# Window attention in pairs of windows: scores by quarter tiles, bias added by VectorE, division after the values

## The chip, the cores and the metric

The kernel runs on all 8 cores of one Trainium2 chip. Each core works alone on one image and one half of the output channels, without collectives. The metric is the device time in microseconds of the slowest core. The times before are 167.29, 167.42 and 167.74 us, with a median of 167.42 us.

## The reference

Four layers follow one another, each `x = x + layer(group_norm(x))` on x of shape (4, 32, 64, 64). The change touches the first one, shifted-window attention, and no other:

```python
x = jnp.roll(x, (-4, -4), axis=(2, 3))
qkv = jnp.einsum('bchw,oc->bohw', x, qkv_w)            # 3 x 4 heads x 8 channels
# 8x8 windows of 64 tokens, 64 windows per image
attn = jnp.einsum('wnqd,wnkd->wnqk', q, k) * 8 ** -0.5
attn = attn + bias[None]                               # per head, from bias_table
attn = attn + mask                                     # -100 between zones, in windows of the last row or column
attn = softmax(attn, axis=-1)
out = jnp.einsum('wnqk,wnkd->wnqd', attn, v)           # back to pixels
out = jnp.einsum('bchw,oc->bohw', out, proj_w) + proj_b
```

After it come an analog-style 3x3 convolution, an up-and-down filter layer and a deformable convolution.

## The kernel before

A core holds its image as 128 partitions: 4 quarters of 16 rows by 32 channels. Each quarter has 2 rows of 8 windows, so that one step n (0 to 15) treats 4 windows at once, one in each quarter. The scores of a step are 4 quarters x 4 heads x 64 x 64 numbers: a tile of 128x512 in PSUM.

**Front.** VectorE takes statistics of xw (L412) and spreads them (`place_stats`, L147). TensorE sums over the quarters (L163), after `keep_warm` matmuls (L188) that compute nothing. VectorE and ScalarE make mean, root and shift (L168 to L182). ScalarE normalises (L500), and TensorE projects keys and queries in two halves of 4 windows (L612). The score matmul (L655) has a contraction of 128: 64 partitions hold channels of two quarters, and the other 64 hold an identity on the left (`LQ`, written by GpSimd at L311) and the relative-position bias on the right (`RK`, loaded by 8 DMAs at L325). So it adds the bias itself, in fp32. Keys and queries have to be spread over heads and quarters by masks (L363, L419, L512, L520), on GpSimd, VectorE and ScalarE. Windows at an edge take a second, bf16, matmul with the zone mask (L658); in the second row of windows every step has at least one.

**A step.** TensorE writes S. VectorE takes the maximum over the keys (L437) and subtracts it (L442). ScalarE takes the exponential (L535). VectorE sums over the keys (L447) and inverts (L452). GpSimd multiplies (L368; VectorE the last one, L477). TensorE transposes four 128x128 blocks (L668), ScalarE copies them to SBUF (L540), and TensorE multiplies with the values (L678: four matmuls with 32 output rows, one for each head's group, that write different partitions). ScalarE copies the result per 4 windows (L547). `project_out` (L695) and `add_rows` (L457) end a row of windows.

**Order.** Each engine has its order written out by hand. TensorE in step n: transposes(n-3), values(n-5), scores(n+2), with the second row's projections among them. VectorE in step n: maximum(n), total(n-2), subtract(n), invert(n-2). S, D and PT have two buffers and E has 8. After the last step come the projections, `add_rows`, `statistics` (L461) and `place_stats` for the next layer's norm, which starts that layer.

```python
    maximum(n, w)
    if before:
        total(n - 2, w - 2)
    subtract(n, w)
    if before:
        invert(n - 2, w - 2)
```

Of the kernel before, what the change touches and what calls it, by code (L numbers as in the profile page):

```python
# [9 lines left out]
ALU = mybir.AluOpType  # L10
ACT = mybir.ActivationFunctionType
AX_X = mybir.AxisListType.X
# [20 lines left out]
NZONE = 2 + 4  # L33
# [118 lines left out]
class Norm:  # L152
# [12 lines left out]
    def vector(self, nc, dve, bank):  # L165
# [49 lines left out]
def attention_layer(nc, d, keep):  # L215
# [3 lines left out]
    with ExitStack() as ctx:  # L219
# [8 lines left out]
        qmask, head_mask = keep["qmask"], keep["head_mask"]  # L228

        zones_in, zone_keys_in = mem.sb("zones_in", [NZONE, P]), mem.sb("zone_keys_in", [NZONE, 3, NH * TOK])  # L230
        zones, zone_keys = mem.sb("zones", [P, P], BF16), mem.sb("zone_keys", [P, 3, NH * TOK], BF16)
        one = mem.sb("one", [P, 3])
        norm = Norm(mem, keep, 0)
        R, Ks = [mem.sb(f"R{u}", [P, NW, TOK]) for u in range(2)], mem.sb("Ks", [P, CH])


        LQ = [[mem.sb(f"LQ{u}{p}", [P, NW, 2, TOK]) for p in range(2)] for u in range(2)]
        RK = [[mem.sb(f"RK{u}{p}", [P, NW, NH * TOK]) for p in range(2)] for u in range(2)]
        Vm = [mem.sb(f"Vm{u}", [P, NW, P]) for u in range(2)]
        D = [mem.sb(f"D{i}", [P, CH]) for i in range(2)]  # L240
        E = [mem.sb(f"E{i}", [P, CH]) for i in range(NW)]
        mx, den, inv = ([mem.sb(f"{n}{i}", [P, 8]) for i in range(2)] for n in ("mx", "den", "inv"))
        PT = [mem.sb(f"PT{i}", [P, 4, P]) for i in range(2)]
        On = mem.sb("On", [P, NW, 2, TOK])

        S = [mem.bank(f"S{i}", [P, CH]) for i in range(2)]
        T = [mem.bank(f"T{i}", [P, 4, P]) for i in range(2)]
        O = [mem.bank(f"O{i}", [P, CH]) for i in range(2)]
        A, Bk = mem.bank("A", [P, CH]), mem.bank("Bk", [P, CH])

        names = ("warm_set w_loaded v_loaded wp_loaded ones_set channel_sums channel_ready id_ready masks_zero masks_set zones_loaded bn0 r_ready q_done k_done q_copied k_copied "
# [1470 lines left out]
```

## Time and profile before

| | before |
|---|---|
| median of 3 runs | 167.42 us |
| the profiled execution's own time | 165.87 us |
| its span (slowest core, core 5) | 164.1 us |
| spans of the 8 cores | 163.0 to 164.1 us |
| busy: PE, DVE, ACT, POOL | 146.1, 119.0, 83.7, 38.8 us |
| first maximum of a score tile | at 14.62 us |
| statistics placed for the second layer | at 56.77 us, for 0.23 us |

PE is the matmul engine, PEld its weight loads, DVE VectorE, ACT ScalarE, POOL GpSimd. An fp32 matmul stands as two records, a transpose as one. Records of PE overlap: the time from one start to the next is what one costs in a run of them, and the duration holds the way through the array and to PSUM as well. VectorE's records overlap too, by about 0.08 us, where the next one doesn't wait for the one before.

### The profile page before, as it was taken

The page shows a single profiled execution, that of the slowest core. Times are in us where ns is not written, and L with a number is a line of the kernel's source. Part 1 is how long each engine was busy: PE and PEld are TensorE (multiplying, and loading weights), DVE is VectorE, ACT ScalarE, POOL GpSimd, SP SyncE. Part 2 cuts the span into 40 slices and gives each one's busy share as a digit, 9 for nine tenths or more (in the row PEclk, how much of TensorE's full clock was granted, in tenths as well). Part 3 has the DMA queues.
Part 4 walks back from the last instruction along what each step waited for, and adds up shares of the span by engine and source line. Part 5 has one row for each costly group of instructions (what it writes and reads, how often), then busy time and mean ns, then how long its engine had stood idle before and what let it go on. Part 6 is the DMA issues. An engine that isn't in the chain of part 4 may idle for free. (4 is left out here: it accounts for less than half of the span.)

```text
span 164.1 us, 3724 instructions; the slowest of 8 cores (163.0 to 164.1 us)
## 1 busy us (share of the span) xinstructions
PE 146.1 (89%) x1477; PEld 93.7 (57%) x1477; DVE 119.0 (73%) x263; ACT 83.7 (51%) x177; POOL 38.8 (24%) x53
## 2 busy tenths in 40 slices
PE   7799987799999897999998999999987999999630
PEld 7677654677765893533576666767784322324430
DVE  6649998679996578484696366444578999978563
ACT  3059999986765546522384734533009664550001
POOL 7827279455567000130000000000000000036000
PEclk9999999999999999999999999999999999999995
DMA  5899920000000000000000000000000104350001
GB/s 143 223 229 224 251 83 6 0 2 4 0 0 0 4 0 0 4 6 0 6 0 0 0 4 0 4 0 2 4 0 11 25 0 58 39 35 0 6 0 64
DMA packets 5770, 5.89 MB, mean 36 GB/s; under 512 B 1260, under 2 KB 5042, under 8 KB 5752
## 3 DMA queue, kind: packets, MB, share of 16 engines
q1 hardware_dynamic: 5752, 5.65, 16.0%
q8 instruction: 12, 0.20, 0.5%
q14 instruction: 6, 0.05, 0.1%
HBM read 4.73 MB, written 0.26 MB: 30 GB/s over the span
## 5 line engine op out<-in xcount | busy, mean ns | idle before, releaser
L655 PE MATMUL S<-RK,LQ 128*128 128x256 f32 x64 | 17.9, 401 | 1.5 <-DVE D L442 1.3
L368 POOL TENSOR_TENSOR E<-E,inv 128x512 f32<-128x512 f32 x15 | 15.6, 1041 | 14.2 <-DVE inv L452 14.1
L1253 POOL TENSOR_TENSOR sums<-sums,lifted 128x512 f32<-128x512 f32 x1 | 1.3, 1285 | 74.6 <-DVE lifted L1334 74.6
L1090 ACT ACTIVATE z<-pair,bias 128x138 f32<-128x138 f32 x32 | 9.4, 377 | 13.4 <-PE pair L1129 13.3
L932 PE MATMUL pair<-xs,w1s 96*32 96x256 f32 (+1 forms) x216 | 15.9, 451 | 0.3 <-DVE xs L821 0.3
L655 PEld LDWEIGHTS S<-RK,LQ 128*128 128x128 f32 x64 | 10.9, 192 | 6.3 <-issue 3.7
L1046 DVE COPY g<-pair 74x512 f32<-74x512 f32 x8 | 5.5, 687 | 11.9 <-PE pair L1149 11.9
L437 DVE TENSOR_REDUCE mx<-S 128x8 f32<-128x512 f32 x16 | 10.8, 678 | 2.9 <-PE S L658 2.5
L932 PEld LDWEIGHTS pair<-xs,w1s 96*32 96x32 f32 x216 | 6.9, 110 | 9.2 <-issue 5.4
L535 ACT ACTIVATE E<-D 128x512 f32<-128x512 f32 x16 | 10.0, 627 | 3.0 <-DVE D L442 2.9
L1148 PE MATMUL pair<-dm,z 128*74 128x64 f32 x128 | 11.3, 235 | 0.0
L188 PE MATMUL pair<-ident 128*128 128x128 f32 x86 | 11.2, 281 | 0.0
L447 DVE TENSOR_REDUCE den<-E 128x8 f32<-128x512 f32 x16 | 10.7, 672 | 0.5 <-ACT E L535 0.5
L442 DVE TENSOR_TENSOR D<-S,mx 128x512 f32<-128x512 f32 x16 | 10.9, 682 | 0.1
L668 PE MATMUL T<-ident,E 128*128 128x128 f32 x64 | 9.8, 276 | 1.2 <-ACT PT L540 0.7
L1148 PEld LDWEIGHTS pair<-dm,z 128*74 128x74 f32 x128 | 9.8, 146 | 1.9 <-issue 1.7
L540 ACT ACTIVATE PT<-T 128x512 f32<-128x512 f32 x16 | 9.5, 596 | 2.3 <-PE O L678 1.5
L188 PEld LDWEIGHTS pair<-ident 128*128 128x128 f32 x86 | 10.1, 192 | 0.9 <-issue 0.8
L182 ACT ACTIVATE root<-mv,eps 128x1 f32<-128x1 f32 x4 | 1.2, 294 | 18.1 <-DVE mv L168 18.1
L668 PEld LDWEIGHTS T<-ident,E 128*128 128x128 f32 x64 | 7.3, 141 | 4.2 <-issue 2.0
L913 ACT ACTIVATE tg<-pair,magic 128x256 f32<-128x256 f32 (+1 forms) x9 | 4.9, 545 | 9.1 <-PE pair L932 8.9
L363 POOL TENSOR_TENSOR RK<-Ks,consts 64x256 f32<-64x256 f32 (+1 forms) x11 | 8.4, 780 | 4.2 <-ACT Ks L508 4.2
(206 smaller groups left out, 305.1 us busy)
## 6 DMA issues: line engine op xcount, KB each, us to landing
RK<-in_biasr SPq DMA_DIRECT2D x8, 256.0 KB, 5.5
xw<-in_xw SPq DMA_DIRECT2D x2, 256.0 KB, 3.4
x<-in_x SPq DMA_DIRECT2D x1, 512.0 KB, 9.1
spread_y<-head_tanh SPq DMA_DIRECT2D x1, 256.0 KB
own_mask<-head_sig SPq DMA_DIRECT2D x8, 32.0 KB, 3.3
out<-y SPq DMA_DIRECT2D x2, 128.0 KB, 1.8
w3p<-in_w3p SPq DMA_DIRECT2D x1, 192.0 KB
w3m<-in_w3m SPq DMA_DIRECT2D x1, 192.0 KB
```

The costliest lines, as they stand in the source:

```text
L188: nc.tensor.matmul(bank[:, 0:P], operand, operand, start=True, stop=True)
L368: nc.gpsimd.tensor_tensor(per_group(E[i % NW]), per_group(E[i % NW]), spread_out(inv[i % 2]), ALU.mult)\
L437: nc.vector.tensor_reduce(mx[i % 2][:, :], per_group(S[i % 2]), AX_X, ALU.max).then_inc(s["mx_ready"], 1)
L442: nc.vector.tensor_tensor(per_group(D[i % 2]), per_group(S[i % 2]), spread_out(mx[i % 2]), ALU.subtract)\
L447: nc.vector.tensor_reduce(den[i % 2][:, :], per_group(E[i % NW]), AX_X, ALU.add).then_inc(s["den_ready"], 1)
L535: nc.scalar.activation(E[i % NW][:, :], D[i % 2][:, :], ACT.Exp).then_inc(s["e_ready"], 1)
L540: nc.scalar.activation(PT[i % 2][:, :, :], T[i % 2][:, :, :], ACT.Copy).then_inc(s["t_copied"], 1)
L655: last = nc.tensor.matmul(bank, LQ[r][p][:, w, :, :].rearrange("p b q -> p (b q)"), RK[r][p][:, w, :], start=True, stop=mask is None)
L668: last = nc.tensor.transpose(T[i % 2][:, g, :], E[i % NW][:, P * g:P * g + P], ident[:, :])
L932: last = nc.tensor.matmul(acc[half][g][C * b:C * b + C, columns], wts[:, 3 * g + row, :], xs[:, b, rows.start + row:rows.stop + row, :].re ...
L1090: nc.scalar.activation(dst, src, ACT.Prelu, bias=bias, alpha=SLOPE).then_inc(s["z_ready"], 1)
L1148: nc.tensor.matmul(sums[:, H * own:H * (own + 1)], z[c % 2][k][:, a, at], dm[:, :], start=own == 0, stop=False)
```

## The change

One step j (0 to 7) now treats two windows of each quarter. The constants are `NPAIR = 8`, `DEEP = 3` (buffers of X, the scores in SBUF), `LAST = 7`, `SHARED = range(0)` (so `copy_scores` and `add_shared` never run). S is now two banks for each of its two buffers; O and V are one bank each. The parts:

- Scores: 8 matmuls for each pair, with 32 rows by 64 columns each, by the quarter's own 32 channels. No identity, bias or zone rows.
- VectorE adds bias and mask from a table in SBUF while it takes the scores from PSUM, then takes the maximum. GpSimd subtracts it (VectorE in the first and last pair, which go window by window).
- No sum over the keys and no multiplication of E: the transposed exponentials are multiplied with the values and with `same_head`, a 0/1 matrix, which gives the sums in 64 columns. VectorE takes the reciprocal of 128 columns (two windows) and multiplies 256 columns (`divide`).
- Loads: one of the bias (128 KB) and one of the masks (384 KB) take the place of eight of the bias, and of two of the zones. GpSimd adds the three masked tables.
- Front: the first row is normalised and projected in parts of 2, 2 and 4 windows, the second by GpSimd; `warm_in` is set over 512 columns; 13 and 6 warming matmuls in place of 10 and 4.

Cut to its core:

```diff
@@ class Norm, def vector(self, nc, dve, bank, shifted=True)
-        dve.wait_ge(self.steps, 2)
-        nc.vector.scalar_tensor_tensor(self.shift[:, :], self.m[:, 0:1], -1.0, self.rstd[:, :], ALU.mult, ALU.mult)\
-            .then_inc(self.steps, 1)
+        if shifted:
...
+        FRONT = [range(0, 2), range(2, 4), range(4, NW)]
+        OUT = [[range(0, 4), range(4, NW)], [range(0, 4), range(4, NW - 1), range(NW - 1, NW)]]
+        OUT_BANKS = [[V[:, :]] * 2, [S[0][:, 0, :], S[0][:, 1, :], S[1][:, 0, :]]]
...
+        def pieces_of(j):
+            return (0, 1) if j in (0, LAST) else (None,)
...
@@ sync
+            sp.dma_start(table[:, 0, :], d["biasr"]).then_inc(s["bias_loaded"], 16)
             sp.dma_start(wqk[:, :], d["wqk"]).then_inc(s["w_loaded"], 16)
-            sp.dma_start(zones_in[:, :], d["zones"]).then_inc(s["zones_loaded"], 16)
-            sp.dma_start(zone_keys_in[:, :, :], d["zone_keys"]).then_inc(s["zones_loaded"], 16)
-            move_bias(0, 0)
             sp.dma_start(wv[:, :], d["wv"]).then_inc(s["v_loaded"], 16)
-            move_bias(0, 1)
+            sp.dma_start(masks[:, :, :], d["masks"]).then_inc(s["masks_loaded"], 16)
...
@@ gpsimd
+            pool.wait_ge(norm.steps, 2)
+            nc.gpsimd.tensor_scalar(R[1][:, :, :].rearrange("p w q -> p (w q)"), xw[:, 1, :], norm.m[:, 0:1], norm.rstd[:, 0:1],
+                                    ALU.subtract, ALU.mult).then_inc(s["r_pool"], 1)
...
+            for i in range(NVARIANT - 1):
+                nc.gpsimd.tensor_tensor(table[:, i + 1, :], masks[:, i, :], table[:, 0, :], ALU.add).then_inc(s["table_ready"], 1)
...
+            for h in range(NH):
+                spread(FRONT[2], h)
...
+            for j in range(1, LAST):
+                pool.wait_ge(s["mx_ready"], pieces_through(j, 1))
+                nc.gpsimd.tensor_tensor(groups(X[j % DEEP]), groups(X[j % DEEP]), spread_out(mx[j % DEEP]), ALU.subtract).then_inc(s["d_pool"], 1)
...
@@ vector
+            norm.vector(nc, dve, O, shifted=False)
+            dve.wait_ge(norm.steps, 2)
+            for windows in FRONT[0:2]:
+                norm.vector_apply(nc, R[0][:, windows.start:windows.stop, :].rearrange("p w q -> p (w q)"),
+                                  xw[:, 0, TOK * windows.start:TOK * windows.stop]).then_inc(s["r_dve"], 1)
...
+            for i, windows in enumerate(FRONT[0:2]):
+                dve.wait_ge(s["k_done"], i + 1)
+                for h in range(NH):
+                    dst, keys, only = keys_for(bank_windows(KEY_BANKS[i], windows), 0, windows, h)
+                    nc.vector.tensor_scalar(dst, keys, only, None, ALU.mult).then_inc(s["k_spread"], 1)
+            def add_bias(j, w):
...
+                dve.wait_ge(s["s_done"], j + 1)
+                after(dve, s["t_done"], 2 * (j - DEEP + 1))
+                dst, src, bias = by_window(X[j % DEEP], w), by_window(S[j % 2], w), bias_of(j, w)
...
+                nc.vector.tensor_tensor(dst, src, bias, ALU.add).then_inc(s["added"], 1)
+            def divide(j, w, count):
...
+                nc.vector.reciprocal(inverse, total).then_inc(s["inv_ready"], 1)
+                dve.wait_ge(s["inv_ready"], count)
...
+                nc.vector.tensor_tensor(dst, value, spread, ALU.mult).then_inc(s["normed"], 1)
...
+            for j in range(LAST):
+                for w in pieces_of(j):
+                    add_bias(j, w)
+                    maximum(j, w)
+                    if j == 0:
+                        subtract(j, w)
+                if j == 1:
+                    dve.wait_ge(s["q_done"], len(FRONT) + 1)
+                    nc.vector.tensor_scalar(LQ[1][:, :, :], bank_windows(V, range(NW)), SCALE, None, ALU.mult).then_inc(s["q_row"], 1)
+                if j >= 3:
+                    divide(j - 3, None, j - 2)
+                if j == 3:
...
+                    for odd, i in VALUE_PIECES:
+                        nc.vector.tensor_copy(*value_piece(1, odd, i)).then_inc(s["v_dve"], 1)
+            for w in range(2):
+                add_bias(LAST, w)
+                maximum(LAST, w)
+                subtract(LAST, w)
+                divide(LAST - 3 + w, None, LAST - 2 + w)
             dve.wait_ge(x_loaded, 16)
             dve.wait_ge(s["proj_done"], 2)
+            add_rows(0, 0)
+            statistics(0, SHIFT, WS, NADD)
+            divide(LAST - 1, None, LAST)
+            dve.wait_ge(s["proj_done"], 3)
+            add_rows(1, 0)
+            for w in range(2):
+                divide(LAST, w, LAST + 1 + w)
+            for i in range(1, 3):
                 dve.wait_ge(s["proj_done"], 3 + i)
+                add_rows(1, i)
...
@@ scalar: per pair the exponential(s), then copy_t(j, 0) and copy_t(j, 1)
+                if j == 0:
+                    copy_keys(1, range(NW), V, len(FRONT) + 1)
...
@@ tensor
+            def scores(j):
...
+                if j >= 2:
+                    pe.wait_ge(s["added"], pieces_through(j - 2, 1))
...
+                for w in range(2):
+                    for quarter in range(NQ):
+                        part, half, b = slice(C * quarter, C * quarter + C), quarter // 2, quarter % 2
+                        last = nc.tensor.matmul(S[j % 2][TOK * b:TOK * b + TOK, half, NH * TOK * w:NH * TOK * (w + 1)], LQ[r][part, first + w, :],
+                                                RK[r][part, first + w, :, :].rearrange("p h k -> p (h k)"), start=True, stop=True)
...
+            def values(j, w):
...
+                after(pe, s["normed"], j)
...
+                    nc.tensor.matmul(sums[part, 0, :], Vm[r][:, first + w, part], PT[j % 2][w][:, g, :], start=True, stop=True)
+                for b in range(2):
+                    for g in range(4):
...
+                        last = nc.tensor.matmul(sums[part, 1, 0:TOK], same_head[:, b, :], PT[j % 2][w][:, g, TOK * b:TOK * b + TOK],
+                                                start=b == 0, stop=b == 1)
...
+                project(0, windows, wk, KEY_BANKS[i], s["k_done"])
+                project(0, windows, wq, QUERY_BANKS[i], s["q_done"])
+                if i == 1:
+                    scores(0)
...
+            for j in range(NPAIR):
+                if j + 2 < NPAIR:
+                    scores(j + 2)
...
+                for w in range(2):
+                    transposes(j, w)
+                if j == 0:
+                    pe.wait_ge(s["k_copied"], 2)
+                    project(1, range(NW), wq, V, s["q_done"])
+                if j == 1:
+                    pe.wait_ge(s["q_row"], 1)
+                    project_v(1)
+                if j == 4:
+                    project_out(0, 0, 2)
+                if j == LAST - 1:
+                    project_out(0, 1, 4)
+                if j > 0:
+                    for w in range(2):
+                        values(j - 1, w)
+            project_out(1, 0, LAST - 1)
+            for w in range(2):
+                values(LAST, w)
+            project_out(1, 1, LAST + 1)
+            project_out(1, 2, LAST + 2)
```

## Rows read from the trace of the kernel before

**Rows 1.** Spans of two cores; span and mean granted TensorE clock.
```profile
core 1: 163.0 us, clock 0.991
core 5: 164.1 us, clock 0.989
```

**Rows 2.** Timeline, core 5, 20 to 43 us: start, us, engine, line, operation.
```profile
21.03 0.64 DVE L437 TENSOR_REDUCE mx<-S 128x8 f32<-128x512 f32 x1
22.88 0.64 DVE L437 TENSOR_REDUCE mx<-S 128x8 f32<-128x512 f32 x1
...
40.39 1.13 PE L655 MATMUL S<-RK,LQ 128*128 128x256 f32 x4
...
41.35 0.27 PE L658 MATMUL S<-zone_keys,zones 128*128 128x256 bf16 x1
41.46 0.60 PE L668 MATMUL T<-ident,E 128*128 128x128 f32 x4
...
41.99 0.43 PE L678 MATMUL O<-PT,Vm 128*32 128x128 f32 x8
...
42.35 1.13 PE L655 MATMUL S<-RK,LQ 128*128 128x256 f32 x4
```

**Rows 3.** Timeline, core 5, the front.
```profile
2.35 4.31 POOL L311 COPY LQ<-ident 64x1024 f32<-64x1024 f32 x4
...
5.95 0.77 DVE L147 TENSOR_TENSOR placed<-stats,consts 128x48 f32<-128x48 f32 x1
...
9.41 1.19 PE L612 MATMUL Bk<-R,wqk 128*128 128x256 f32 x2
...
14.62 0.69 DVE L437 TENSOR_REDUCE mx<-S 128x8 f32<-128x512 f32 x1 [0.26 <-PE S L655]
```

**Rows 4.** Timeline, core 1, the front.
```profile
8.04 0.16 DVE L170 RECIPROCAL rstd<-root 128x1 f32<-128x1 f32 x1 [0.36 <-ACT root L182]
...
9.18 0.67 PE L612 MATMUL Bk<-R,wqk 128*128 128x256 f32 x2 [0.96 <-ACT R L500]
```

**Rows 5.** Groups by shape, VectorE: count, busy us, mean ns, idle before.
```profile
L442 DVE TENSOR_TENSOR D<-S,mx 128x512 f32<-128x512 f32 x16 | 10.9, 682 | 0.1
...
L447 DVE TENSOR_REDUCE den<-E 128x8 f32<-128x512 f32 x16 | 10.7, 672 | 0.5 <-ACT E L535 0.5
...
L1303 DVE TENSOR_TENSOR xdiff<-xs 128x2992 f32<-128x2992 f32 x1 | 3.3, 3275 | 0.1
L452 DVE RECIPROCAL inv<-den 128x8 f32<-128x8 f32 x16 | 3.1, 194 | 0.1
...
L477 DVE TENSOR_TENSOR E<-E,inv 128x512 f32<-128x512 f32 x1 | 1.1, 1057 | 0.0
...
L170 DVE RECIPROCAL rstd<-root 128x1 f32<-128x1 f32 x4 | 0.7, 163 | 1.4 <-ACT root L182 1.4
```

**Rows 6.** Timeline, core 5, matmuls of later layers.
```profile
62.40 1.91 PE L923 MATMUL pair<-pad,ident 32*32 32x384 f32 x48 [0.60 <-DVE pad L858]
...
92.92 0.74 PE L1148 MATMUL pair<-dm,z 128*74 128x64 f32 x8
```

**Rows 7.** Groups by shape, ScalarE and GpSimd.
```profile
L535 ACT ACTIVATE E<-D 128x512 f32<-128x512 f32 x16 | 10.0, 627 | 3.0 <-DVE D L442 2.9
L540 ACT ACTIVATE PT<-T 128x512 f32<-128x512 f32 x16 | 9.5, 596 | 2.3 <-PE O L678 1.5 <-PE T L668 0.7
...
L368 POOL TENSOR_TENSOR E<-E,inv 128x512 f32<-128x512 f32 x15 | 15.6, 1041 | 14.2 <-DVE inv L452 14.1
L363 POOL TENSOR_TENSOR RK<-Ks,consts 64x256 f32<-64x256 f32 x7 | 4.2, 635 | 4.0 <-ACT Ks L508 4.0
```

**Rows 8.** Page, DMA issues: line, operation, count, KB each, us to landing.
```profile
RK<-in_biasr SPq DMA_DIRECT2D x8, 256.0 KB, 5.5
```

**Rows 9.** Timeline, core 5, the end of the layer.
```profile
46.90 0.68 DVE L442 TENSOR_TENSOR D<-S,mx 128x512 f32<-128x512 f32 x1
...
55.33 0.75 DVE L457 TENSOR_TENSOR x<-O,x 128x96 f32<-128x96 f32 x6 [0.41 <-PE O L695]
...
56.77 0.23 DVE L147 TENSOR_TENSOR placed<-stats,consts 128x72 f32<-128x72 f32 x1
```

More of the change, by code:

```diff
@@ L32 @@
 NROW = RQ // WS
-NZONE = 2 + 4
+NPAIR = NROW * NW // 2
+NVARIANT = 4
+DEEP = 3
 TOK = WS * WS
@@ L292, in residual_pieces @@
                 rows = x[:, first:first + SHIFT, :]
-                out = out_bank(r, windows)[:, CH // 2 * half:CH // 2 * (half + 1)].rearrange("p (w y x) -> p w y x", w=NW, y=SHIFT)
-            last = min(windows.stop, NW - 1)
-            whole = rows[:, :, SHIFT + WS * windows.start:SHIFT + WS * last].rearrange("p y (w x) -> p w y x", x=WS)
-            pieces = [(whole, out[:, windows.start:last])]
+                out = bank[:, CH // 2 * half:CH // 2 * (half + 1)].rearrange("p (w y x) -> p w y x", w=NW, y=SHIFT)
+            last, pieces = min(windows.stop, NW - 1), []
+            if windows.start < last:
+                whole = rows[:, :, SHIFT + WS * windows.start:SHIFT + WS * last].rearrange("p y (w x) -> p w y x", x=WS)
+                pieces += [(whole, out[:, windows.start:last])]
             if windows.stop == NW:
@@ new lines, in pieces_through, with sums_of, keys_for, bank_windows @@
+        def pieces_through(j, w):
+            return j + 2 if w is None else (j > 0) * (j + 1) + 1 + w if j in (0, LAST) else j + 2
+        def sums_of(j, w):
+            bank, half = (V, 0) if j == LAST and w == 1 else (O, w)
+            return bank[:, 2 * P * half:2 * P * (half + 1)].rearrange("p (k q) -> p k q", k=2)
+        def keys_for(bank, r, windows, h):
+            return RK[r][:, windows.start:windows.stop, h, :], bank, head_mask[:, h:h + 1]
+        def bank_windows(bank, windows):
+            return bank[:, TOK * windows.start:TOK * windows.stop].rearrange("p (w q) -> p w q", q=TOK)
@@ L377, in _, with spread @@
[L377 to L387 removed]
+            def spread(windows, h):
+                dst, keys, only = keys_for(Ks[0][:, windows.start:windows.stop, :], 0, windows, h)
+                nc.gpsimd.tensor_tensor(dst, keys, only.rearrange("p (o i) -> p o i", o=1).broadcast_to([P, len(windows), TOK]), ALU.mult)\
+                    .then_inc(s["spread"], 1)
@@ L455, in add_rows @@
+            def add_rows(r, i):
                 for half in range(r + 1):
-                    for dst, src in residual_pieces(r, half, windows):
+                    for dst, src in residual_pieces(r, half, i):
                         nc.vector.tensor_tensor(dst, src, dst, ALU.add).then_inc(s["x_added"], 1)
@@ new lines, in copy_keys, with spread_keys @@
+            def copy_keys(r, windows, bank, done):
+                act.wait_ge(s["k_done"], done)
+                nc.scalar.activation(Ks[r][:, windows.start:windows.stop, :], bank_windows(bank, windows), ACT.Copy).then_inc(s["k_copied"], 1)
+            def spread_keys(h):
+                dst, keys, only = keys_for(Ks[1][:, :, :], 1, range(NW), h)
+                act.wait_ge(s["k_copied"], 2)
+                nc.scalar.activation(dst, keys, ACT.Identity, scale=only).then_inc(s["k_act"], 1)
```

557 lines of the change are left out of this document (223 added, 334 removed).

## The prediction, made before the change was run

> **What bounds the kernel now.** I read the cores first: the slowest, core 5, spans 164.1 us and core 1 spans 163.0 [rows 1]. The change ends with the first layer, so I cut the timeline of core 5 at the row that places the next layer's statistics, 56.77 + 0.23 = 57.0 us [rows 9]. What comes behind it stays as it is and starts earlier. The first maximum starts at 14.62 [rows 3] and the last subtraction ends at 46.90 + 0.68 = 47.6. So the layer has a front of 14.6, sixteen steps in 33.0 and an end of 9.4 us.
>
> In the first row of windows VectorE sets the pace: maximum to maximum is 22.88 - 21.03 = 1.85 us, with three instructions of 0.60 and a reciprocal between them. In the second row TensorE does: scores start at 40.39 and 42.35, 1.96 apart, made up of 0.96 scores, 0.11 zone mask, 0.53 transposes and 0.36 values, back to back [rows 2]. Both engines are nearly full, so a gain there has to relieve both.
>
> In the front, the same two records of projection take 1.19 us on core 5 and 0.67 on core 1 [rows 3, 4]: TensorE runs at half pace on core 5, and most of the 1.1 us between the two cores is that.
>
> **Cost of a pair on VectorE.** Between 512 and 2,992 columns a two-input operation grows by (3.275 - 0.682) / 2480 = 1.05 ns a column, so 1,024 columns take 1.22 us; a reduction has the same size at 512 (0.672) and I take 1.22 for it as well [rows 5]. The maximum waits for the addition before it (0.03), and what doesn't wait overlaps by 0.08: addition 1.25, maximum 1.14. The reciprocal is the price that decides. It takes 163 ns for 1 column and 194 for 8 [rows 5], or 4.4 ns a column, against 1.05 for everything else. If all of the 31 ns is slope, 128 columns take 0.163 + 127 x 0.0044 = 0.72; if it is a fixed part, 0.163 + 0.13 = 0.29. I take 0.72, as its own rows give it, and keep 0.29. The product over 256 columns from PSUM is 0.41 by the same slope, 0.34 with overlap. So `divide` costs 0.72 + 0.03 + 0.34 = 1.08 and a pair 1.25 + 1.14 + 1.08 = 3.47 us, against 2 x 1.85 = 3.7 and 2 x 1.96 = 3.9 now.
>
> **Cost of a pair on TensorE.** A 256-column record costs (0.96 / 4) 0.21 to 0.24. Twelve 32x32 matmuls of 384 columns and twelve of 448, 48 records, took 1.91 us together [rows 6]; one after another they would take over 16, so tiles in different rows and columns of the array run side by side. The four 32x64 score matmuls of a window then cost 2 records of 0.213, and a pair 4 x 0.213 + 0.03 to start + 0.09 to change tile shape (what the transposes lose ahead of the values: 0.53 against 4 x 0.11 [rows 2]) = 0.97. Transposes: 8 x 0.109 + 0.09 = 0.96. Values: two records of 0.107 and 0.134 for a window, 0.24. Sums: four groups of records with 64 columns; such a record costs about 0.067 (eight took 0.74, which holds one full latency of about 0.26 [rows 6]), 0.27 a window. With the change of shape, 2 x 0.51 + 0.09 = 1.1. A pair costs 3.03, against 3.9 now: the zone mask and half of the scores go, and the sums come.
>
> **The others.** GpSimd grows by (1041 - 635) / 256 = 1.6 ns a column: 1,024 columns take 1.85 [rows 7]. The exponential lies between 0.63 and 1.25 for 1,024; I take 1.1, as the start-up is paid once. ScalarE then has 1.1 + 2 x 0.6 = 2.3. Neither bounds a pair of 3.47. The latency of a pair, from its scores to its transposes, is 0.97 + 0.2 + 1.25 + 1.22 + 1.9 + 1.15 = 6.7, under the 2 x 3.47 + 0.97 that two steps of lead give. The eight bias loads of 256 KB [rows 8] leave for 512 KB; nothing is seen waiting for them, so they count nothing.
>
> **Where an engine blocks another.** VectorE's tiny `placed` starts at 5.95 and ends at 6.72, and GpSimd's copies run from 2.35 to 6.66 [rows 3]. It takes 0.23 in the last of [rows 9]. L477, VectorE with two SBUF inputs, takes 1.06 at 512 columns beside GpSimd, where L442 with one input in PSUM takes 0.68 [rows 5]. So such an operation waits for GpSimd's to end. The copies are gone, which gives the front 0.2 net of the longer `warm_in`. But the subtractions of the first pair have both inputs in SBUF, beside GpSimd's normalising, tables and spreads: I charge 0.4 each. In the last pair GpSimd's 1.85 began 2.5 us before VectorE's subtraction and are over.
>
> The Trainium skill, "SBUF — State Buffer", section "Who interferes with whom", says that a VectorE instruction with two SBUF inputs contends with a GpSimd one that reads SBUF, as a lock; the trace agrees, with 5.95 to 6.72 against 6.66. The sum would not change by it.
>
> **The sum, as VectorE's clock.** Statistics placed at 6.5; root and reciprocal done 1.5 later (core 1: 8.04 + 0.16 [rows 4]), 8.0. Two windows normalised 0.3, projected at full pace 0.43 + 0.2, four spreads of 128 columns 0.27 each: 9.9. Scores 0.9 + 0.2: first addition at **11.0**, 3.6 earlier. The thirteen warming matmuls end later than the ten did, which favours full pace on core 5 as well.
> - Pair 0, in halves: 2 x (3 x 0.71 + 0.4) = 5.0, to 16.0.
> - Pair 1: 2.4, then the queries of row two, which wait for exponential, transposes, key copy and projection (0.7 + 0.6 + 0.1 + 0.85 + 0.2 behind 16.0) and take 0.7: 19.15. This wait is new.
> - Pair 2: 2.4, to 21.55. Pair 3: 2.4, to 23.95; its `divide(0)` waits for the values of pair 0, which stand behind maximum(1) 18.4 + 1.9 + 1.15 + 0.96 + value projection 0.9 + 1.1 + 0.2 = 24.65: 25.75. Four value copies of 0.34: 27.1.
> - Pairs 4, 5, 6 at 3.47: 37.5.
> - Pair 7 in halves with a `divide` each: 2 x (2.13 + 1.08) = 6.4, to 44.0.
> - End: residual and statistics of row one 1.5, divide(6) 1.1, one residual 0.5, values(7) behind it (0.8 until read), two half divides 0.7 each, projection 0.8, residuals 0.5, statistics 0.75, placed 0.25: **51.2**.
>
> 57.0 - 51.2 = 5.8 us. Of the profiled execution, 165.87 - 5.8 = 160.1; that one lies 1.55 under the median of the runs, so the median goes from 167.42 to **161.6 us**. Some 3.6 are gained in the front, 1.4 in the pairs and 0.8 at the end.
>
> **Rivals.**
> - *The reciprocal is cheap* (0.29 for 128 columns). A pair on VectorE falls to 3.04, level with TensorE's 3.03. By the same walk pair 7 starts at 36.45 and ends at 42.1, and the layer ends at 49.05: 7.95 gained, 159.5 us. Against it: the 31 ns between 1 and 8 columns.
> - *Two of four score tiles at a time.* Quarters 0 and 1 lie in different rows of the array but write the same PSUM bank, on different partitions; in the 32x32 rows the tiles of different rows had banks of their own, so the trace doesn't show this case. Scores then cost 1.8 a pair, and TensorE 3.9. The same walk gives 46.2 in place of 44.0: 163.8 us. The Trainium skill, "TensorEngine Tiling (Array Packing)", section "Gotcha 1: PSUM Pressure", says that row tiles cannot access one bank at the same time; by that rule this is the case that comes.
> - *Half pace somewhere inside.* TensorE waits some 2 us in the first two pairs. If it then runs one pair at half pace, as core 5 did in its front, that pair takes 6.1 in place of 3.03, of which 0.4 is slack: 2.6 more, 164.2 us.
> - *The score tiles run one after another.* This is the one that ends slower: 8 matmuls of 0.43 are 3.5 us a pair, TensorE has 5.6, and walking its own order (scores(0) to 13.4, each step 5.6, the projections between) the values of pair 5 end at 57.3 in place of 42.6: 14.7 more, 176.3 us. It decides from scores of 2.3 us a pair on, where the whole gain is spent. Against it stand the 48 records in 1.91 us.
>
> **Chances.** Main case 0.60, cheap reciprocal 0.14, two at a time 0.12, half pace 0.06, one after another 0.04, and 0.04 for waits I haven't found that take all of it. The range 159.0 to 164.8 holds the first four, with the unknown prices at their ends, apart from a half pace that lasts longer. A measurement of this kernel tells 0.3%, 0.5 us. Faster 0.92, same 0.03, slower 0.05.
>
> **What the profile after would show.** Right: the first addition near 11.0; a reciprocal of 128 columns near 0.72; additions of a pair 3.5 apart in pairs 4 to 6, with VectorE never idle; scores of a pair within 1.0; GpSimd's subtraction near 1.85; the next statistics placed near 51.2. Wrong: scores over 1.5; a wait of VectorE for scores in pairs 4 to 6; subtractions of pair 0 far over 1.1; an end over 9 us behind the last subtraction; or other layers with another length than before, which would be no part of this argument.

## The result and the profile after

The changed kernel takes 164.62 us (median of 4 runs, 164.59 to 164.99), against 167.58 (167.29 to 167.97) for the kernel before in the same measurement: a ratio of 0.983, 95% interval 0.981 to 0.985. That is 3.0 us faster. The forecast was a gain of 5.8 us and 161.6 us, so the time lies inside the range (159.0 to 164.8), near its upper end, and the gain is about half of what was worked out.

In the changed kernel's profile the cores come first (span and mean granted TensorE clock of each):

```profile
core 0: 162.2 us, clock 0.977
...
core 2: 160.9 us, clock 0.988
...
core 6: 160.9 us, clock 0.987
```

Cores 2 and 6 are 1.3 us shorter at a higher clock; the six others span 162.1 to 162.2. Before, too, cores differed by 1.1 [rows 1], but there most of the difference lay in the front. The windows of 2 us show where it lies now (busy us of PE, PEld, DVE, ACT, POOL with counts, then the granted clock, DMA share, GB/s):

```profile
core 0: us, PE busy (x) PEld busy (x) DVE busy (x) ACT busy (x) POOL busy (x), PEclk, DMA share, GB/s
20.00:22.00 2.00, 0.73 (x4) 0.73 (x5) 1.97 (x3) 1.06 (x1) 0.76 (x2) 0.87 0.00 0
22.00:24.00 2.00, 2.00 (x12) 2.00 (x11) 1.64 (x2) 1.48 (x3) 1.52 (x2) 0.50 0.00 0
24.00:26.00 2.00, 2.00 (x56) 1.68 (x59) 0.06 (x1) 1.88 (x3) 1.66 (x1) 0.78 0.00 0
...
core 2: us, PE busy (x) PEld busy (x) DVE busy (x) ACT busy (x) POOL busy (x), PEclk, DMA share, GB/s
...
22.00:24.00 2.00, 2.00 (x37) 1.88 (x39) 1.97 (x2) 1.64 (x4) 1.67 (x1) 1.00 0.00 0
24.00:26.00 2.00, 1.96 (x59) 1.28 (x49) 1.30 (x3) 1.60 (x3) 1.85 (x1) 1.00 0.00 0
```

Core 0 falls to 0.50, the 1.2 GHz level; core 2 stays at 1.00, 2.4 GHz. The timeline of TensorE on core 0 shows what that costs and what stood before it:

```profile
18.10 1.09 PE L646 MATMUL S<-RK,LQ 32*64 32x256 f32 x16
21.27 1.81 PE L655 MATMUL T<-ident,X 128*128 128x128 f32 x8 [2.07 <-ACT X L564]
22.87 1.91 PE L621 MATMUL V<-wv,R 128*128 128x128 f32 x8
```

And the same on core 2:

```profile
21.66 1.09 PE L655 MATMUL T<-ident,X 128*128 128x128 f32 x8 [2.07 <-ACT X L564]
22.59 1.06 PE L621 MATMUL V<-wv,R 128*128 128x128 f32 x8
```

Both wait 2.07 us for the exponential of pair 1. Behind it the transposes and the value projection take 1.81 + 1.91 us on core 0 and 1.09 + 1.06 on core 2, 1.57 more. The first row also shows 16 score records, four 32x64 tiles side by side, in 1.09 us.

VectorE's timeline on core 0, pair 1 to the addition of pair 4, and then single lines up to the end of the layer (45.02 is the last subtraction):

```profile
15.61 1.21 DVE L451 TENSOR_TENSOR X<-S,table 128x1024 f32<-128x1024 f32 x1
16.86 1.22 DVE L457 TENSOR_REDUCE mx<-X 128x16 f32<-128x1024 f32 x1
18.21 0.69 DVE L503 TENSOR_SCALAR LQ<-V 128x512 f32<-128x512 f32 x1
...
21.20 1.22 DVE L451 TENSOR_TENSOR X<-S,table 128x1024 f32<-128x1024 f32 x1
22.45 1.22 DVE L457 TENSOR_REDUCE mx<-X 128x16 f32<-128x1024 f32 x1
25.95 0.96 DVE L479 RECIPROCAL inv<-O 128x128 f32<-128x128 f32 x1 [2.27 <-PE O L677]
26.94 0.42 DVE L484 TENSOR_TENSOR On<-O,inv 128x256 f32<-128x256 f32 x1
27.28 1.77 DVE L510 COPY Vm<-V 64x256 f32<-64x256 f32 x4
29.08 1.23 DVE L451 TENSOR_TENSOR X<-S,table 128x1024 f32<-128x1024 f32 x1
...
32.80 1.21 DVE L451 TENSOR_TENSOR X<-S,table 128x1024 f32<-128x1024 f32 x1
...
36.50 1.21 DVE L451 TENSOR_TENSOR X<-S,table 128x1024 f32<-128x1024 f32 x1
...
40.21 0.68 DVE L451 TENSOR_TENSOR X<-S,table 128x512 f32<-128x512 f32 x1
...
45.02 0.69 DVE L461 TENSOR_TENSOR X<-X,mx 128x512 f32<-128x512 f32 x1
...
46.95 0.81 DVE L489 TENSOR_TENSOR x<-V,x 128x448 f32<-128x448 f32 x3
...
50.59 0.56 DVE L479 RECIPROCAL inv<-O 128x64 f32<-128x64 f32 x1 [0.38 <-PE O L677]
...
54.65 0.23 DVE L149 TENSOR_TENSOR placed<-stats,consts 128x72 f32<-128x72 f32 x1
```

The layer ends at 54.88 us instead of 57.0 [rows 9]; the forecast had 51.2. By the marks with which the prediction cut the layer before (14.6, 33.0 and 9.4 us), the front now takes 11.32, the pairs up to the end of the last subtraction 45.71 - 11.32 = 34.4, and the end 9.2. So the front gained 3.3 us and the pairs lost 1.4, where the prediction had the pairs gain 1.4. On core 2, where the clock holds, the pairs take 44.51 - 11.70 = 32.8: they gained nothing that counts there either. The groups by shape (count, busy us, mean ns, idle before) give the prices, VectorE first:

```profile
L457 DVE TENSOR_REDUCE mx<-X 128x16 f32<-128x1024 f32 x6 | 7.3, 1220 | 0.2
L451 DVE TENSOR_TENSOR X<-S,table 128x1024 f32<-128x1024 f32 x6 | 7.3, 1216 | 0.0
L479 DVE RECIPROCAL inv<-O 128x128 f32<-128x128 f32 x7 | 6.6, 949 | 2.3 <-PE O L677 2.3
L484 DVE TENSOR_TENSOR On<-O,inv 128x256 f32<-128x256 f32 x7 | 3.0, 424 | 0.2
L461 DVE TENSOR_TENSOR X<-X,mx 128x512 f32<-128x512 f32 x4 | 3.0, 740 | 0.1
...
L510 DVE COPY Vm<-V 64x256 f32<-64x256 f32 x4 | 1.7, 418 | 0.1
...
L397 POOL TENSOR_TENSOR X<-X,mx 128x1024 f32<-128x1024 f32 x6 | 11.4, 1902 | 14.4 <-DVE mx L457 14.4
...
L564 ACT ACTIVATE X<-X 128x1024 f32<-128x1024 f32 x6 | 6.3, 1056 | 3.7 <-POOL X L397 3.7
```

In pairs 4 to 6 the additions start at 29.08, 32.80, 36.50 and 40.21: 3.70 apart, with no idle time of VectorE, where 3.47 was forecast. Almost every price stands as forecast. The reciprocal (949 ns against 720) does not, and the value copies (418 each against 340) do not.

### The profile page after: what moved, and what is told of

It reads as the page before. It is cut to its first block and busy times, and to the rows that moved or that the text cites. A ratio compares the mean times of both kernels' runs of the same rounds, so it can differ in the third digit from the quotient of the medians.

```text
span 162.2 us, 4299 instructions; the slowest of 8 cores (160.9 to 162.2 us)
## 1 busy us (share of the span) xinstructions
PE 140.6 (87%) x1808; PEld 91.3 (56%) x1808; DVE 121.0 (75%) x246; ACT 71.9 (44%) x151; POOL 27.7 (17%) x33
## 5 line engine op out<-in xcount | busy, mean ns | idle before, releaser
L397 POOL TENSOR_TENSOR X<-X,mx 128x1024 f32<-128x1024 f32 x6 | 11.4, 1903 | 14.4 <-DVE mx L457 14.4
L655 PE MATMUL T<-ident,X 128*128 128x128 f32 x64 | 9.0, 280 | 3.5 <-ACT X L564 3.5
L1153 PE MATMUL pair<-dm,z 128*74 128x64 f32 x128 | 11.3, 235 | 0.0
L564 ACT ACTIVATE X<-X 128x1024 f32<-128x1024 f32 (+1 forms) x10 | 8.9, 888 | 5.3 <-POOL X L397 3.7
L655 PEld LDWEIGHTS T<-ident,X 128*128 128x128 f32 x64 | 6.8, 141 | 6.3 <-ACT X L564 5.1
L457 DVE TENSOR_REDUCE mx<-X 128x16 f32<-128x1024 f32 (+1 forms) x10 | 10.1, 1006 | 0.3
L451 DVE TENSOR_TENSOR X<-S,table 128x1024 f32<-128x1024 f32 (+1 forms) x10 | 10.0, 1002 | 0.3 <-PE S L646 0.2
L673 PE MATMUL O<-PT,Vm 128*32 128x128 f32 x120 | 6.7, 298 | 2.9 <-DVE On L484 2.5
L646 PE MATMUL S<-RK,LQ 32*64 32x256 f32 x128 | 8.7, 387 | 0.6 <-DVE RK L439 0.6
L479 DVE RECIPROCAL inv<-O 128x128 f32<-128x128 f32 (+1 forms) x8 | 7.2, 900 | 2.6 <-PE O L677 2.6
L191 PE MATMUL T<-warm_in 128*128 128x128 f32 x38 | 6.5, 345 | 1.5 <-DVE warm_in L404 1.5
```

The costliest lines, as they stand in the source:

```text
L191: nc.tensor.matmul(bank[:, 0:P], operand, operand, start=True, stop=True)
L397: nc.gpsimd.tensor_tensor(groups(X[j % DEEP]), groups(X[j % DEEP]), spread_out(mx[j % DEEP]), ALU.subtract).then_inc(s["d_pool"], 1)
L451: nc.vector.tensor_tensor(dst, src, bias, ALU.add).then_inc(s["added"], 1)
L457: nc.vector.tensor_reduce(per_group(mx[j % DEEP], w), groups(X[j % DEEP], w), AX_X, ALU.max).then_inc(s["mx_ready"], 1)
L564: nc.scalar.activation(groups(X[j % DEEP], w), groups(X[j % DEEP], w), ACT.Exp).then_inc(s["e_ready"], 1)
L646: last = nc.tensor.matmul(S[j % 2][TOK * b:TOK * b + TOK, half, NH * TOK * w:NH * TOK * (w + 1)], LQ[r][part, first + w, :], RK[r][part, f ...
```

## The experiments

Spans are those of the slowest core; "quiet" is a core whose clock stays at 1.00 through the pairs. Quiet cores differ among themselves by up to 1 us, since their first additions do (11.3 to 12.4 us). The experiments ran in four sets on three chips, and a ratio is to the kernel before in the same set. The changed kernel itself was repeated in the first set only; the kernels nearest to it in the second and fourth set, with the front warmers back and with instructions added, took 164.6 to 164.7. Each clock is that of the one profiled execution of a run.

**The changed kernel again**, on the experiments' chip, beside the first three below. 

> The changed kernel as it is, on the same chip as the next three, as the one they are held against: 164.6 us, and six of eight cores 1.3 us longer than the other two, with TensorE at half its clock from about 21 to 25 us on the six.

165.21 us (164.68 to 165.61), ratio 0.990 (0.983 to 0.997). Cores 5, 6 and 7 show the fall at 22 us and span 162.1 to 162.3; cores 0 to 4 do not and span 160.8 to 161.7. So three cores fell where six were expected, and which ones fall is not fixed.

**Reciprocal of few sums.** Only 4 of the 64 sums of each window are inverted; the division by the others is left out:

```
-                nc.vector.reciprocal(inverse, total).then_inc(s["inv_ready"], 1)
+                nc.vector.reciprocal(inverse[few], total[few]).then_inc(s["inv_ready"], 1)
```

> The reciprocal is taken of 4 of the 64 sums of each window only, the others are multiplied by 1: the division of most numbers is left out. Theory (VectorE bounds the layer from pair 3 on, and the reciprocal at 0.95 us for 128 columns is what was priced too low): additions of pairs 4 to 6 go from 3.70 apart to about 3.1, where TensorE's own 3.07 takes over, and the layer ends 4 to 5 us earlier, 160.1 us. Rival (TensorE or the wait of the values for the division sets the pace, the reciprocal lies beside it): under 1 us.

161.29 us (161.27 to 161.32), ratio 0.966 (0.960 to 0.971). Slowest cores span 158.8, quiet ones 157.2: 3.5 us less on either kind. A whole reciprocal fell by 0.74 us and a half one by 0.38; seven and two of them are 6.0 us of VectorE's time, of which 3.5 come out as span. So this one instruction does set the pace, though for less than the 4 to 5 us of the theory.

**Warmers in the gap.** Eight matmuls that compute nothing before the transposes of pair 1:

```
+                if j == 1:
+                    pe.wait_ge(s["v_act"], len(VALUE_PIECES))
+                    keep_warm(nc, O, ident[:, :], 8)
```

> Eight matmuls that compute nothing fill TensorE's wait between scores(3) and the transposes of pair 1. Theory (in that wait of 2 us the clock falls to half, and the slow transposes and value projection make VectorE wait 1.3 us longer for the values of pair 0): no core shows a granted clock under 1 between 20 and 26 us, all eight cores take what the two quick ones take, and the time falls by 1.3 us to 163.3. Rival (the fall comes from something else, as the load of all cores, or only moves to a later stretch): 164.6, with the fall still there.

164.23 us (164.17 to 165.02), ratio 0.984 (0.978 to 0.990), whose interval overlaps that of the changed kernel. No core falls at 22 us any more. But on core 5 the windows read:

```profile
32.00:34.00 2.00, 1.83 (x60) 1.52 (x64) 1.97 (x3) 1.06 (x1) 0.78 (x1) 0.87 0.03 8
34.00:36.00 2.00, 2.00 (x17) 1.24 (x10) 1.97 (x4) 0.00 (x0) 1.42 (x1) 0.50 0.00 0
```

and core 2 shows the same. They stand behind the next stretch in which TensorE waits, between 30 and 32 us (0.34 us busy of 2.00 on core 5), where values(2) wait for a product that stands behind the value copies on VectorE. The slowest core sets the time, so a fall that moves to a later place on two cores gives back little. This is the rival's second half: the fall moved.

**Value copies on ScalarE.** The four copies of row two go from VectorE, behind pair 3, to ScalarE, behind the exponential of pair 2:

```
-                    for odd, i in VALUE_PIECES:
-                        nc.vector.tensor_copy(*value_piece(1, odd, i)).then_inc(s["v_dve"], 1)
...
+                    for odd, i in VALUE_PIECES:
+                        nc.scalar.activation(*value_piece(1, odd, i), ACT.Copy).then_inc(s["v_dve"], 1)
```

> The four value copies of the second row go from VectorE (1.77 us in pair 3) to ScalarE, between its exponential and its copies of pair 2. Theory (VectorE is the bound there, its scores wait ready): the addition of pair 4 starts 1.5 to 1.8 us earlier and the time falls by 1.5 us to 163.1. Rival (the values of pair 1 come late, since ScalarE's copies now stand ahead of the transposed ones, and VectorE waits for them at divide(1)): under 0.5 us.

162.56 us (162.32 to 162.72), ratio 0.973 (0.968 to 0.979). Quiet cores span 158.8, where the shortest of the changed kernel's span 160.5 to 161.0: the 1.77 us of copies, in full. Six of eight cores still fall at 22 us. The time fell by 2.65 us, more than the copies are worth; some 0.5 of it lies outside the spans (below).

**Both.** 

> The changed kernel with two things at once: eight warming matmuls ahead of the transposes of pair 1, and the value copies of row two on ScalarE. Theory (two losses inside the pairs, each with its own place: the clock falls behind the 2.07 us in which TensorE waits for the exponential of pair 1, and the copies hold up the addition of pair 4 by 1.77 us): the two add up, no core shows a granted clock under 1.00 between 20 and 26 us, every core spans about 158.8 us as cores 1 and 4 did with the copies alone, and the time is 161.0 to 161.3 us, 1.3 under the copies alone. Rival (the fall only moves to the next wait, as on two cores of the run with warmers alone, at 32 us): 162.0 to 162.6, with a clock of 0.5 somewhere between 28 and 38 us on some core.

161.39 us (160.97 to 161.41), ratio **0.964** (0.961 to 0.967). No core shows a clock under 1.00 between 0 and 150 us; spans are 158.7 to 159.5, and core 3, with its first addition at 11.31, ends the layer at 51.23 + 0.23 = 51.46. The same core of the changed kernel's profile, also with a first addition at 11.31, fell and ended at 54.84: 3.4 us, which is 1.77 for the copies and 1.6 for the half pace. TensorE on core 3:

```profile
19.12 2.05 PE L191 MATMUL O<-ident 128*128 128x128 f32 x16
21.27 1.09 PE L655 MATMUL T<-ident,X 128*128 128x128 f32 x8
```

The warmers end when the exponential is there, and what follows runs at full pace. The two losses add up as theory said, and this kernel, which computes everything, beats both. Here the fall has no second place to go: the next wait of TensorE, 1.83 us before values(2) with the warmers alone, is gone with the copies.

**The reciprocal on ScalarE**, as exp(-ln(sum)), on top of both.

```
+                nc.scalar.activation(inv[:, :, :], total, ACT.Ln).then_inc(s["ln_ready"], 1)
+                act.wait_ge(s["ln_ready"], j + 1)
+                nc.scalar.activation(inv[:, :, :], inv[:, :, :], ACT.Exp, scale=-1.0).then_inc(s["inv_ready"], 1)
```

> As the kernel with warmers and copies moved, and the reciprocal of the sums made by ScalarE for all but the last pair, as exp(-ln(sum)), in the time in which it waits for the transposes. Theory (VectorE's 0.95 us reciprocal is the term that sets the pace of pairs 4 to 6): additions 2.95 us apart there in place of 3.70, bounded by VectorE's 1.22 + 1.22 + 0.42 or TensorE's 3.07; ScalarE has 1.06 + 1.19 + two small ones of about 0.3; 3.0 to 3.6 us less than the kernel without it, 157.4 to 158.3 us. Rival 1 (the two small operations, which wait for the sums, hold up the copies of the transposes, and the pace stays near 3.4): 159.5 to 160.5. Rival 2 (the two functions lie in different tables, with a load at each change, visible as idle time of ScalarE of over a microsecond ahead of each): over 165 us.

190.45 us, ratio 1.137 (1.134 to 1.141). ScalarE's timeline on core 0:

```profile
37.65 1.28 ACT L575 ACT_TABLE_LOAD   x1
39.87 0.28 ACT L575 ACTIVATE inv<-O 128x128 f32<-128x128 f32 x1 [0.93 <-PE O L689]
40.16 1.28 ACT L577 ACT_TABLE_LOAD   x1
41.46 0.31 ACT L577 ACTIVATE inv<-inv 128x128 f32<-128x128 f32 x1
```

The operations take 0.28 and 0.31 us, but each change of function loads a table for 1.28: 14 loads, 18.0 us of the 29 by which the time grew. TensorE's mean granted clock also fell, to 0.91 to 0.94. The Trainium skill, "ScalarE activation tables: per-element evaluation and per-set limits", section "What a function is on this engine", gives 1283 ns for two functions in different sets; the trace agrees. Rival 2 came, and says nothing on the reciprocal's share. Whether the two functions can be had from one table here was not tried.

**Front warmers back to 10 and 4.** 

> The changed kernel with 10 and 4 warming matmuls in the front again in place of 13 and 6. Theory (the added warmers are what keeps the front at full clock; the kernel before had core 0 at 0.5 to 0.67 between 8 and 12 us): some cores run the projections of the front at half pace, first addition at 11.9 to 12.3 us on them in place of 11.3 to 11.7, slowest core 0.5 to 1.2 us longer, 165.3 to 166.2 us. Rival (the warmers added do nothing, since the projections come earlier now): 164.6 to 165.2 us, first additions as before.

164.67 us (164.54 to 165.71), ratio 0.985 (0.982 to 0.988), first additions at 11.31 to 12.08 us on the eight cores (11.31 to 12.41 in the repeat of the changed kernel), no clock under 1.00 between 0 and 20 us on any. The theory falls: the added warmers gained nothing here.

**Pair 0 whole.**

```
-            return (0, 1) if j in (0, LAST) else (None,)
+            return (0, 1) if j == LAST else (None,)
```

> The changed kernel with pair 0 whole on VectorE and ScalarE as the pairs behind it, in place of block by block. Theory (the halves cost VectorE about as much as they gain the exponential): add 1.22, maximum 1.22 and a subtraction of 1.2 to 1.9 end at 15.0 to 15.6 us, the exponential of 1.06 ends at 16.3 to 16.7 where the second half ends at 16.36 now, transposes of pair 0 within 0.4 us of 16.2, and the time within 0.5 us of the changed kernel's: 164.4 to 165.2. Rival (the halves bring the transposes and all behind them forward by the 0.7 us of one half): 165.3 to 165.9.

163.47 us (162.97 to 164.84), ratio 0.978 (0.975 to 0.982): lower than either case. On core 4 the transposes of pair 0 start at 16.75 in place of 16.22, but the addition of pair 1 starts at 15.12 in place of 15.61, and so its transposes at 20.77 in place of 21.27, each with the first addition at 11.31. So the halves serve pair 0 and cost pair 1, and the division of pair 0 comes 0.2 us sooner without them. The clock held at 22 us on all cores, and fell between 30 and 38 on four. TensorE's wait says why:

```profile
20.77 1.09 PE L655 MATMUL T<-ident,X 128*128 128x128 f32 x8 [1.05 <-ACT X L564]
```

It is 1.05 us long in place of 2.07, with no warmer in it, and another 0.5 us of waiting now lies before the scores of pair 2. So this run bears out, by another edit, that the long wait is what brings the fall at 22 us. The slowest cores' spans (161.1 to 163.0 in six runs) are some 0.5 us lower; the rest of the 1.1 us lies outside the spans (below).

**All three moved.** 

> The kernel with warmers ahead of the transposes of pair 1 and the row-two value copies on ScalarE, and pair 0 whole on VectorE and ScalarE as well. Theory (the whole pair 0 brings the divide of pair 0 forward by 0.2 us where the clock holds, as 24.12 against 24.33 us in the runs before, and each of the three is worth the same beside the others): 161.0 to 161.3 us. Rival (with pair 0 whole TensorE waits longer before its transposes, and its clock falls between 30 and 36 us on some cores, as it did with that edit alone): slowest core over 160 us, 162 us or more.

161.54 us (161.40 to 161.68), ratio 0.966 (0.963 to 0.969). No clock falls, and the forecast 0.2 us does not come: beside the other two the whole pair 0 is worth nothing that can be told.

**Half the bias on GpSimd in pairs 4 to 6.**

```
-        SHARED = range(0)
+        SHARED = range(4, NPAIR - 1)
```

and `add_shared(j + 1)` ahead of `subtract(j)` on GpSimd. 

> The kernel with warmers and moved value copies, and in pairs 4 to 6 half of the bias added by GpSimd again, from a copy of the scores that ScalarE makes, ahead of GpSimd's subtraction. Theory (VectorE's own work sets the pace of these pairs, whatever operation of it is taken away): VectorE has 0.69 + 1.22 + 0.95 + 0.42 less overlaps, 3.1 to 3.2 us a pair in place of 3.70, TensorE 3.07, GpSimd 1.9 + 1.0; 1.1 to 1.6 us less than without the edit, 159.8 to 160.3 us. Rival (GpSimd's 2.9 us a pair, in series between one maximum and the next exponential, delays the maximum or the subtraction): pace 3.6 or more and 161.4 us or more.

167.33 us, ratio 0.998 (0.995 to 1.001). VectorE's addition is down to 0.68 us, and additions are 4.8 to 4.9 apart (26.04, 30.95, 35.75 on core 2). GpSimd's subtraction of pair 2 and ScalarE show why:

```profile
21.73 1.91 POOL L399 TENSOR_TENSOR X<-X,mx 128x1024 f32<-128x1024 f32 x1 [1.24 <-DVE mx L457]
...
25.84 0.60 ACT L564 ACTIVATE X<-S 128x512 f32<-128x512 f32 x1 [1.21 <-PE S L646]
26.34 1.05 ACT L559 ACTIVATE X<-X 128x1024 f32<-128x1024 f32 x1
...
30.64 0.60 ACT L564 ACTIVATE X<-S 128x512 f32<-128x512 f32 x1 [0.67 <-PE S L646]
31.13 1.05 ACT L559 ACTIVATE X<-X 128x1024 f32<-128x1024 f32 x1
```

The copy of the scores of pair j + 2 stands ahead of the exponential of pair j. The exponential of pair 2 could run from 23.64 on, where its subtraction ends, and starts at 26.34, behind a copy that waits for scores; transposes, values and the next scores follow it round. The rival's own wait is there too (VectorE waits 1.17 us for GpSimd's half before a maximum), but the copy's ends later. So the rival's pace came by another wait than the rival named, and the theory was not tested. The same with pair 0 whole, 

> As the kernel with half of the bias of pairs 4 to 6 on GpSimd, with pair 0 whole. Theory: 0.2 us less than it, 159.6 to 160.1 us if that edit gains as reckoned. Rival: as there, or a fall of the clock behind 30 us that costs the slowest core about 1 us.

 took 165.94 us (165.70 to 167.65), ratio 0.994 (0.991 to 0.997). Both kernels have runs near 165.9 and near 167.4, the longer ones with a core at 165.3 to 165.7 us and a mean clock of 0.976 or 0.977; the two medians differ by which kind of run is the more frequent.

**Few reciprocals on top of both.** 

> The kernel with warmers and moved value copies, and the reciprocal of 4 of 64 sums of a window only (the division of the other sums is left out). Theory (the three terms that the forecast had too small are independent: 0.95 us of reciprocal, 1.77 of copies, 1.3 of half pace): reciprocals took 3.9 us by themselves, of which TensorE's 3.07 a pair and its output projections now leave a part: additions about 3.07 apart, no core at half clock inside the pairs, 157.3 to 158.2 us. Rival (TensorE bounds all pairs as soon as the copies are away, and the reciprocal was worth its time only beside them): 159 us or more.

159.11 us (158.77 to 159.20), ratio 0.951 (0.948 to 0.954); spans 156.6 to 157.3. That is 2.3 us under the kernel with the reciprocals, where 3.3 to 4.0 were expected. VectorE now waits for TensorE:

```profile
25.85 1.23 DVE L452 TENSOR_TENSOR X<-S,table 128x1024 f32<-128x1024 f32 x1 [0.47 <-PE S L648]
...
28.92 1.23 DVE L452 TENSOR_TENSOR X<-S,table 128x1024 f32<-128x1024 f32 x1
...
31.35 0.21 DVE L481 RECIPROCAL inv<-O 128x8 f32<-128x8 f32 x1
...
32.37 1.23 DVE L452 TENSOR_TENSOR X<-S,table 128x1024 f32<-128x1024 f32 x1 [0.36 <-PE S L648]
...
36.30 0.69 DVE L452 TENSOR_TENSOR X<-S,table 128x512 f32<-128x512 f32 x1 [0.36 <-PE S L648]
```

The steps are 3.07, 3.45 and 3.93 us: TensorE's pair, then the same with 0.32 us of waiting for an exponential (29.16), then with the 1.03 us output projection of row one. Theory took the terms to be independent, and they are not: the reciprocal is worth its time only down to TensorE's pace. The time falls between the two cases and nearer to the rival.

**What lies outside the spans.** A run's time less its slowest core's span is 1.67 to 1.85 us for the kernel before in 23 runs. It is 2.22 to 2.43 for the changed kernel, 2.3 to 2.5 for the runs with few reciprocals, with warmers alone and with the front warmers back, and 1.8 to 2.0 for the kernels with the copies moved or pair 0 whole. Eight instructions that do nothing were added to one engine's program, to the kernel with warmers and moved copies first:

> The kernel with warmers and moved value copies, and eight one-column memsets more on VectorE in its idle first microseconds. The time less the slowest core's span was 1.85 us without them. Theory (the length of VectorE's program sets the part outside the spans; the kernels with the small value have the shorter ones): 2.3 to 2.5 us. Rival (it does not): 1.8 to 1.95. The spans stay at 158.7 to 159.6 in both.

1.84 and 1.88 us, time 161.41.

> The same kernel with eight one-column square roots more on ScalarE in its idle first microseconds. Theory (VectorE's program alone sets the part outside the spans): 1.8 to 1.95 us. Rival (any engine's program moves it): another value, up to 2.5.

1.84 and 1.93 us, time 161.29. Then to the changed kernel:

> The changed kernel with the eight memsets on VectorE; 2.40 us outside the spans without them. Theory (length of VectorE's program): 2.4 or more. Rival (what counts is where the program lies and not how long it is): either value may come, 1.85 as well as 2.40.

2.28 to 2.55 us in seven of 8 runs, 1.91 in one; time 164.68.

> The changed kernel with the eight square roots on ScalarE; 2.40 us outside the spans without them. Theory (length of VectorE's program): 2.4. Rival (where the programs lie): either value may come.

2.39 and 2.46 us, time 164.58. The length of these programs does not set it. One run in eight at the other value, of the same kernel, says that it is no fixed property of a program either. What sets it stays open, and some 0.5 us of the gain of every kernel with the copies moved or pair 0 whole is of this kind and not explained.

## Where the prediction was right and where it failed

**Right.** VectorE bounds the pairs and never idles in pairs 4 to 6; the score tiles of the four quarters run side by side, 1.02 us from the first of a pair to the transposes behind them (25.80 to 26.82) against 0.97, TensorE's pair is 3.07 against 3.03; GpSimd's subtraction is 1.90 against 1.85, the exponential 1.06 against 1.1; the wait for the queries of row two is there, if short (18.08 to 18.21 us). The later layers keep their length (164.1 - 57.0 = 107.1 us before, 162.2 - 54.9 = 107.3 after). The front was sized nearly right: the first addition is at 11.32, forecast 11.0. Apart from the added warmers, no run takes the front's changes one by one, so which of them gained the 3.3 us is not shown.

The rule on PSUM banks that the second rival rested on (the Trainium skill, "TensorEngine Tiling (Array Packing)", section "Gotcha 1: PSUM Pressure") is not borne out: quarters 0 and 1 write one bank on different partitions, and the 16 records of a pair took 1.09 us, not 1.8.

**Wrong.** VectorE's clock on core 0, beside the forecast and the quiet core 2:

| mark, us | forecast | core 0 | core 2 |
|---|---|---|---|
| first addition | 11.0 | 11.32 | 11.70 |
| addition of pair 3 | 21.55 | 21.20 | 21.60 |
| division of pair 0 | 24.65 | 25.95 | 24.74 |
| addition of pair 4 | 27.1 | 29.08 | 27.87 |
| addition of pair 7 | 37.5 | 40.21 | 39.01 |
| end of layer | 51.2 | 54.88 | 53.67 |

Core 2's first addition is later because its first thirteen warming matmuls take 5.66 us, against 4.54 on core 0, and the norm's matmul stands behind them. Core 0 is 0.35 us ahead of the walk at pair 3 and 3.7 behind it at the end. In between lie:

- *The reciprocal, 1.9 us.* The step that failed is "I take 0.72, as its own rows give it": a slope drawn over 7 columns, from 1 to 8, was carried to 128. It measured 0.56 at 64 columns and 0.95 at 128, 6.1 ns a column; from 8 columns (0.194 [rows 5]) to 64 it is 6.5. The error is 0.23 us each in seven whole divisions, four up to pair 6, two in pair 7 and one in the end, and 0.1 and 0.17 in the two halves, which were priced at 0.7 and start 0.80 apart, the second ending 0.87 on. It is also most of what the end was too short by (7.93 against 7.2). The range for the price, 0.29 to 0.72, ended at my own value: nothing above it was kept, though the trace had no row of that size to bound it. The Trainium skill, "VectorE: DVE Perf Modes", section "First, the fixed hardware budget", says that this instruction divides iteratively with a repeat count of 8, which makes a price of several additions a column no surprise; the trace has six times, 6.1 ns against 1.05, and no run here shows the repeats. Cut to 4 sums by itself, it gave back 3.5 us of span.
- *Half pace behind TensorE's wait, 1.6 us.* This was a rival, at 6 in 100. It came on six of eight cores in the profiled run, and on three in its repeat. The wait of 2.07 us that leads to it was in the forecast ("TensorE waits some 2 us in the first two pairs"). With eight cores, of which the slowest counts, a fall that may come on each was the case to expect: all eight timed runs of the changed kernel have a core at 162.2 us or more with a mean clock of 0.979 or less. The main sum gave that wait no cost. Its size was forecast as 2.6 us and is 1.6. That the time of 164.6 is near this rival's 164.2 is chance: other misses and the offset below make up the sum.
- *The value copies, 0.4 us*, 1.77 in place of 1.36: copies of 64 partitions and 256 columns were priced by slope alone.

The subtractions of pair 0 took 0.77 and 0.81 us with GpSimd at work, 0.1 more than the 0.69 of pair 7, and not the 0.4 more that was charged. That saved 0.6, the first addition came 0.3 late, and the difference is the 0.35 by which core 0 was ahead. These terms leave some 0.15 us without a name.

One of the prediction's own signs of being wrong came. "An end over 9 us behind the last subtraction" is what the profile shows: 54.88 - 45.71 = 9.2, and as much on core 2, where the walk has 51.2 - 42.9 = 8.3 (its last subtraction ends at 44.0 - 1.08 = 42.9). Four reciprocals stand in that stretch, and they are 0.73 of the 0.9 that it is longer. Scores over 1.5 us and a wait for scores in pairs 4 to 6 did not come. Some of its sums also don't come out: the terms listed for the end add up to 7.6 us and not 7.2 (51.6 in place of 51.2), unless some of them overlap; its split of the gain, 1.4 in the pairs and 0.8 at the end, does not follow from its own marks, which give 1.1 and 1.1; and with a cheap reciprocal the same walk has pair 7 at 35.8, not 36.45.

**From the layer to the time.** The misses are 3.7 us in the layer and 0.2 behind it. The part outside the spans grew by 0.66 (165.87 - 164.1 = 1.77 before, 164.63 - 162.2 = 2.43 after), which the forecast left as it was. Against that, the forecast carried over 1.55 us by which the profiled execution of before lay under its median; after, the profiled execution is at the median. 3.7 + 0.2 + 0.66 - 1.55 = 3.0, which is 164.6 - 161.6. So that the time lies inside the range is luck: without the 1.55, which has nothing to do with the mechanism, the misses alone lead to 166.2. The 1.55 belonged to the kernel before: its timed runs beside the later experiments have slowest cores at 165.3 to 165.7 us more often than at the 164.1 of its profile, while its quiet cores have 162.9. Among quiet cores the change is worth 162.9 - 160.6 = 2.3 us.

A gain as large as the forecast one is there to be had, but by other means than the forecast's: with the copies moved and the gap warmed, and the reciprocal at its full price, 161.4 us.

## What to carry to other kernels

A price that decides is not to be read off rows at a sixteenth of its size or less: bound it above as well as below, above all for an operation whose slope already stands out. When work moves between engines, walk each engine for its longest new wait: TensorE may come back from it at half pace, and on eight cores the slowest one pays for it. A few matmuls in that wait cured it only together with the removal of the next wait. And one that takes work off the bounding engine has to look at what its helpers queue behind: here a copy ahead of an exponential cost more than a whole half addition saved.

## What the runs showed of the hardware

- A reciprocal on VectorE takes 163 ns for 1 column [rows 5], 0.21 us for 8 read from PSUM, 0.56 for 64 and 0.95 for 128, also from PSUM; a product of 256 columns takes 0.42.
- Of cores that run the same program with the same wait of 2.07 us, some fall to 1.2 GHz behind it and some do not (six of eight in one profiled run, three in another). With eight warmers in the wait, or with a wait of 1.05 us in its place, none of eight fell there.
- Four matmul tiles of 32x64, two of which write one PSUM bank on different partitions, run side by side: 16 records of 256 columns in 1.09 us.
- The part of a run outside its cores' spans lies at 1.7 to 2.0 or at 2.2 to 2.55 us, and differs among nearly equal programs; what sets it is open.
